# A graph-attention kernel: the scores lag two items behind the expansion in two layers, and the softmax chain moves by one slot on three engines

## What was changed

In the first two layers TensorE scores item i - 2 instead of i - 1 in slot i; the scores of items 14 and 15 fall in slots 0 and 1 of the next group, and the wait for the relu stands ahead of the expansion. The logits' last matmul and their copy move from slot 0 to slot 1 in those layers. In all layers TensorE's four later links of the chain move from slots 2, 4, 6, 8 to 3, 5, 7, 9, ScalarE's from 2, 6, 7 to 3, 7, 8, and VectorE's first three from the ends of steps 0, 1, 2 to the ends of steps 1, 2, 3. VectorE's fourth, which waits for m_ready, moves from the end of step 3 to step 4, behind that step's two adds and ahead of its Dm and multiply. The multiply of step 4 still waits for the exponentials, and the rescaling (ScalarE slot 9, VectorE step 5) stays.

```diff
 # ScalarE
-                        if second and i == 0:
+                        if second and i == (1 if l < 2 else 0):
                             act.wait_ge(logits_done, up(logits_done))
...
-                        if second and i == 2:
+                        if second and i == 3:
                             act.wait_ge(ends_turned, up(ends_turned))
...
-                        if second and i == 6:
+                        if second and i == 7:
                             act.wait_ge(dif_turned, up(dif_turned))
...
-                        if second and i == 7:
+                        if second and i == 8:
                             act.wait_ge(drop_ready, up(drop_ready))
 # TensorE
                         freed = i % 4 == 0 and (late or (second and i > GI // 2))
+                        older = i - 2 if i >= 2 else GI + i - 2
+                        if l < 2 and (first if i >= 2 else second):
+                            pe.wait_ge(relu_done, up(relu_done))
                         if first and l < 2:
                             expand(i, freed)
-                        if second and i == 0:
-                            if l < 2:
-                                pe.wait_ge(relu_done, up(relu_done))
-                                score(GI - 1)
+                        if second and (i == 2 if l < 2 else i == 1 and not first):
+                            pe.wait_ge(logits_copied, up(logits_copied))
+                        if l < 2 and (first if i >= 2 else second):
+                            score(older)
+                        if second and i == (1 if l < 2 else 0):
                             pe.wait_ge(lin_ready, up(lin_ready))
                             nc.tensor.matmul(pL[:, 0:P], lin[:], ident[:],
                                              start=False, stop=True).then_inc(logits_done, 1)
-                        if first and l < 2 and i > 0:
...
-                            pe.wait_ge(relu_done, up(relu_done))
-                            score(i - 1)
...
-                            if i == 2:
+                            if i == 3:
                                 pe.wait_ge(scan_done, up(scan_done))
...
-                            if i == 4:
+                            if i == 5:
                                 pe.wait_ge(carry_ready, up(carry_ready))
...
-                            if i == 6:
+                            if i == 7:
                                 pe.wait_ge(dif_ready, up(dif_ready))
...
-                            if i == 8:
+                            if i == 9:
                                 pe.wait_ge(fx_ready, up(fx_ready))
 # VectorE
+                        if second and s == 4:
+
+                            dve.wait_ge(m_ready, up(m_ready))
...
+                            v.tensor_scalar(fr[0:1, 1, 0:H], fr[0:1, 0, 0:H], 0.0, None, ALU.min).then_inc(drop_ready, 1)
+                            v.tensor_copy(by_head(end_row[:, 0])[:, :, 0], by_head(Fout)[:, :, GI]).then_inc(flags_free, 1)
                         at = weighed(2 * s, b, second, late)
...
-                        if second and s == 0:
+                        if second and s == 1:

                             dve.wait_ge(logits_ready, up(logits_ready))
...
-                        if second and s == 1:
+                        if second and s == 2:

                             dve.wait_ge(rows_ready, up(rows_ready))
...
-                        if second and s == 2:
+                        if second and s == 3:

                             dve.wait_ge(carry_turned, up(carry_turned))
...
-                        if second and s == 3:
-
-                            dve.wait_ge(m_ready, up(m_ready))
...
```

More of the change, by code:

```diff
@@ L936, in edge_pe @@
                 up, settle, state = tally()
-                settled = {3: wg_done, 5: relu_done, 7: scan_done, 9: carry_ready, 10: dif_ready, 11: dt_ready, 12: fx_ready, 13: lin_ready,
+                settled = {2: wg_done, 5: relu_done, 7: scan_done, 9: carry_ready, 10: dif_ready, 11: dt_ready, 12: fx_ready, 13: lin_ready,
                            14: logits_copied}
@@ L994, in body @@
                                              start=False, stop=True).then_inc(logits_done, 1)
-                        if first and l < 2 and i > 0:
-                            if second and i == 1:
-                                pe.wait_ge(logits_copied, up(logits_copied))
-                            pe.wait_ge(relu_done, up(relu_done))
-                            score(i - 1)
-                        if second and not first and i == 1:
-                            pe.wait_ge(logits_copied, up(logits_copied))
                         if first and l == 2:
@@ L1339, in body @@
                                 v.memset(end_row[:], -BIG).then_inc(edge_done, 1)
+                        if second and s == 4:
+                            dve.wait_ge(m_ready, up(m_ready))
+                            mh = me[:, 0:HG].rearrange("p (h i) -> p h i", h=H)
+                            link(v.tensor_tensor(fr[0:1, 0, 0:H], by_head(end_row[:, 0])[:, :, 0], mh[0:1, :, 0], ALU.subtract))
+                            if l < 2:
+                                v.tensor_tensor(G[:, c, :, D + 4:ROW], mh.rearrange("p h i -> p i h"),
+                                                last_items[:, bass.ds(k0 - GI, GI)].unsqueeze(2).to_broadcast([P, GI, 4]), ALU.mult)
+                            linked()
+                            v.tensor_scalar(fr[0:1, 1, 0:H], fr[0:1, 0, 0:H], 0.0, None, ALU.min).then_inc(drop_ready, 1)
+                            v.tensor_copy(by_head(end_row[:, 0])[:, :, 0], by_head(Fout)[:, :, GI]).then_inc(flags_free, 1)
                         at = weighed(2 * s, b, second, late)
```

## What the kernel has to compute

```python
xl = (x @ Wl).reshape(n, H, C)
xr = (x @ Wr).reshape(n, H, C)
e = jax.nn.leaky_relu(xl[src] + xr[dst], NEG_SLOPE)
logits = jnp.einsum('ehc,hc->eh', e, att)
m = jax.ops.segment_max(logits, dst, num_segments=n)
ex = jnp.exp(logits - m[dst])
denom = jax.ops.segment_sum(ex, dst, num_segments=n)
alpha = ex / (denom[dst] + 1e-16)
msg = xl[src] * alpha[:, :, None]
out = jax.ops.segment_sum(msg, dst, num_segments=n)
return out.reshape(n, H * C) + b
...
# third layer: the logits are sums of one number of the source and one of the target
e = leaky_relu(s1[:, src] + s2[:, dst], ALPHA)
```

## Where the time went without the edit

| what | value |
|---|---|
| time, median of 3 runs (lowest to highest) | 4640.77 us (4634.67 to 4642.28) |
| profiled execution, its time and its span | 4637.82 us, 4635.7 us |
| TensorE matmul / weight load, busy in the span | 86% / 71% |
| VectorE / GpSimd / ScalarE, busy in the span | 70% / 60% / 27% |
| TensorE matmul busy, 400 to 1450 us (first layer's edges) | 1029.23 of 1050 us |
| TensorE matmul busy, 2000 to 3100 us (second layer's edges) | 1078.22 of 1100 us |
| TensorE matmul busy, 3300 to 4450 us (third layer's edges) | 834.58 of 1150 us |
| VectorE busy in the same three stretches | 727.27, 762.05, 916.88 us |
| granted TensorE clock in the same three stretches | 1.00, 1.00, 0.88 |

### Its profile

One profiled execution on the slowest core, in us unless ns is written; L12 is line 12 of the kernel. 1 busy time (PEld: TensorE's weight loads), 2 busy tenths in 40 slices (PEclk: granted clock), 3 DMA queues, 4 the chain that ended last, 5 costly groups with the idle time before them and its releaser, 6 DMA issues. The chain is left out here.

```text
span 4635.7 us, 118018 instructions
## 1 busy us (share of the span) xinstructions
PE 3995.8 (86%) x31866; PEld 3302.6 (71%) x31867; DVE 3245.2 (70%) x8270; ACT 1259.4 (27%) x4244; POOL 2800.4 (60%) x2917
## 2 busy tenths in 40 slices
PE   2899999999999798999999999995667777777776
PEld 1688888888888677888888888884545555555544
DVE  4756667666666764666767666667568888888885
ACT  1633333333333264333333333322311111111103
POOL 2676666666666324666666666652177777777750
PEclk9999999999999999999999999998978988988887
DMA  2344444444444223444444444433454554544433
GB/s 61 108 125 113 108 113 108 112 109 113 108 113 108 57 70 106 109 113 108 113 108 112 111 110 113 108 91 97 147 137 135 141 136 134 139 134 135 131 92 109
DMA packets 333887, 520.92 MB, mean 112 GB/s; under 512 B 152887, under 2 KB 219617, under 8 KB 333809
## 3 DMA queue, kind: packets, MB, share of 16 engines
q0 software_dynamic: 120320, 338.39, 27.9%
q1 hardware_dynamic: 213489, 181.58, 13.2%
HBM read 484.14 MB, written 35.46 MB: 112 GB/s over the span
## 5 line engine op out<-in xcount | busy, mean ns | idle before, releaser
L628 POOL DMA_INDIRECT gathered<-table,idx x2496 | 2615.5, 1048 | 1189.2 <-issue 665.8
L1027 PE MATMUL pS<-gathered,Dm 128*128 128x264 f32 x4992 | 1698.9, 425 | 294.6 <-DVE gathered L1350 290.7
L1329 DVE TENSOR_TENSOR acc_mem<-acc_mem,pS 128x264 f32 x2496 | 1057.5, 424 | 378.5 <-DVE acc_mem L1329 223.9
L775 ACT ACTIVATE reluT<-pZ 128x256 f32<-128x256 f32 x1664 | 636.8, 383 | 1642.9 <-PE pZ L976 1516.0
L1027 PEld LDWEIGHTS pS<-gathered,Dm 128*128 128x128 f32 x4992 | 805.7, 202 | 376.5 <-DVE gathered L1350 369.8
L970 PEld LDWEIGHTS pZ<-DT,x 128*128 x9984 | 848.9, 99 | 283.2 <-issue 9.3
L970 PE MATMUL pZ<-DT,x 128*128 128x128 bf16 x9984 | 1026.1, 220 | 8.8 <-DVE DT L1294 8.8
L981 PE MATMUL pL<-reluT,attpad 128*128 128x128 f32 x6656 | 1021.7, 276 | 1.3 <-ACT reluT L775 1.3
L976 PE MATMUL pZ<-ident,gathered 128*128 128x128 f32 x3328 | 931.6, 280 | 13.0 <-DMA gathered<-table,idx 13.0
L981 PEld LDWEIGHTS pL<-reluT,attpad 128*128 128x128 f32 x6656 | 885.5, 193 | 2.0 <-ACT first_row L772 1.8
L1350 DVE TENSOR_TENSOR gathered<-gathered 128x512 f32<-128x512 f32 x1248 | 856.0, 686 | 0.0
(11 more groups left out here) (188 smaller groups left out, 3453.4 us busy)
## 6 DMA issues: line engine op xcount, KB each, us to landing
DT<-rel_dram SPq DMA_DIRECT2D x156, 512.0 KB
gathered<-table,idx POOLq DMA_INDIRECT x2496
flags<-flag_dram SPq DMA_DIRECT2D x832, 32.0 KB
span_row<-flag_dram SPq DMA_DIRECT2D x1664, 0.1 KB
table<-xls SPq DMA_DIRECT2D x147, 132.0 KB, 2.0
gathered<-table SPq DMA_DIRECT2D x98, 132.0 KB, 2.1
gathered<-in_x SPq DMA_DIRECT2D x98, 128.0 KB, 2.1
hx_dram<-gathered SPq DMA_DIRECT2D x49, 128.0 KB, 1.7
```

The lines of the kernel that those rows point to most:

```text
L628: nc.gpsimd.indirect_dma_start(out=G[:, b, i, :], out_offset=None, in_=tab[l], in_offset=bass.IndirectOffsetOnAxis(ap=idx[:, b, i:i + 1], ...
L775: nc.scalar.activation(reluT[:, i % 4, :], z_slot(i), ACT.Relu).then_inc(relu_done, 1)
L1027: nc.tensor.matmul(pS[:, i % 4, 0:ROW], Dm[:, i % 8, :], G[:, at[0], at[1], :], start=True, stop=True).then_inc(seg_done, 1)
L1329: link(v.tensor_tensor(acc_at(n), acc_at(n), pS[:, n % 4, 0:ROW], ALU.add))
```

## Expected

TensorE was taken to set the pace in the first two layers, GpSimd in the third; about 28 us more in the former and 5 us back in the latter gave 4664 us, range 4625 to 4685.

## Timing with the edit

Slower: a run takes 0.67% more time than it did.

The changed kernel takes 4672.29 us (median of 8 runs, 4670.69 to 4677.01), the kernel before beside it 4641.62 us (8 runs). The ratio is 1.0067, with a 95% interval of 1.0056 to 1.0078: slower by about 31 us. The profiled execution spans 4670.0 us, where that of before spans 4635.7.

A forecast was written before the change was run, and what follows sets the result against it.

The forecast's parts named there:

- The wait in front of slot 8: First two layers: about 2.45 us of work follows slot 7's load where the slot allows 1.46, a wait of 1.0 us.
- its four terms: After slot 7's load: 0.73 us until VectorE's fourth link begins, the link 0.4, Dm 0.60, the multiply 0.69.
- the claim that the longer lag brings almost nothing: First two layers: scores never wait for the relu in a way worth naming, so their longer lag alone gives almost nothing.
- The net of new wait and old waits: First two layers: 1.1 us less 0.8, or 0.3 us a group, over some 100 groups about 28 us more.
- the new wait: First two layers, slot 8: 1.0 us in every group, 1.1 with the restart of TensorE's pipeline.
- The two old waits: First two layers, weighted sum waiting for VectorE's multiply: 0.67 us a group, some 0.8 with restart; about half in slot 4.
- The third layer: GpSimd is the pace, filling 580 of 600 us; VectorE's waits for the chain get shorter; 5 us expected back.
- its 20.5 us of waits: Third layer: what GpSimd's work leaves of 600 us, the most that could come back, some 40 us over the layer.

## Looking back

### Why the prediction was right, and where two of its terms were wrong

**The outcome and its cause.** The change costs 30.7 us of 4641.62 (ratio 1.0067, interval 1.0056 to 1.0078). Two things make it up. In the first two layers the second transpose moved from slot 6 to slot 7, while its exponentials are still needed by slot 8's weighted sum; TensorE's idle time ahead of the weighted sums rose from 10.5 to 15.3 us in 400 us, and a group from about 25.54 to 25.72 us. In the third layer GpSimd's gathers set the pace, and they grew from 1.025 to 1.082 us in the mean, because more of them now begin while VectorE is in a multiply, or in the one-hot tile Dm right behind the moved link, and then wait for it (208 against 117 in a multiply, at 1.30 us instead of an undisturbed 0.945). With the third layer's links put back alone the kernel took 4662.45 us beside 4642.13, so some 20 us are the first two layers' and some 10 the third's. (By the two traces the edges of the first two layers lost 15.9 us and those of the third 17.3.)

**The wait in front of slot 8, forecast: right.** The step was that 2.45 us of work would follow slot 7's load where the slot allows 1.46 (its four terms, 0.73, 0.4, 0.60 and 0.69, add up to 2.42). The trace of after shows 2.49 us between the loads of slots 7 and 8. With only VectorE's Dm taken out from behind its fourth link in those layers, the group fell by 0.60 us, Dm's length, to 25.12, and the kernel took 4613.61 us. That run kept the scores two items behind and the logits in slot 1, so these cost nothing that counts, and without its waits a group takes 24.7 us in either kernel; the claim that the longer lag brings almost nothing also held, as the scores' waits for the relu were 1.3 us in the whole kernel before.

**Its size: the term was too large.** The net of new wait and old waits was put at 0.3 us a group and 28 us in all. It was 0.16 to 0.19 us a group, 15.9 us over the two stretches of edges, 19.4 up to the third layer's first logits. In the new wait the restart of TensorE's pipeline was counted on top, at 1.1 us in all, but the whole lengthening of the slot was 2.49 less 1.46 us, 1.03, of which the weight load was idle for 0.95. The two old waits, of slots 4 and 8, had lengthened their slots by 0.51 and 0.34 us, 0.85 where 0.8 was put down.

**The third layer: the wrong sign.** The step was that GpSimd is the pace there, that the shorter chain could therefore give back at most its 20.5 us of waits in 600 us, and that 5 us would come. That GpSimd is the pace was right, and VectorE's waits did get shorter (18.4 to 0.6 us for the maximum, in 600 us). What failed is the unspoken part: that a gather's length stays as it is. It rose by 57 ns in the mean, 47 us over the layer's 816 gathers, of which 29 us came back because GpSimd waited less between them. When the third layer's multiply took its second input from PSUM in both kernels, the mean gathers came out alike (0.996 and 0.992 us) and the changed kernel's third layer was the shorter one (1070.1 against 1084.2 us). So it is the long gathers, and not the moved chain, that made the layer longer; of the 14 us a part may be the granted TensorE clock, which was 0.94 there against 0.90.

The two errors, 28 forecast where about 20 came and 5 gained where 10 or more were lost, partly cancel: 8 us too many in the first two layers, 15 or more too few in the third. That the forecast of 4664 us came within some 8 us is in part luck.

**Still open.** Why the new order puts VectorE's multiplies onto the starts of gathers (208 of 813 against 117) is not explained. They do not meet at random: in 48 of 51 groups of the kernel after a gather begins either 0.02 to 0.04 us after the start of step 4's Dm or 0.54 to 0.56 us ahead of it, where in the kernel before these distances are spread, from 0.96 us ahead to 1.23 behind. A gather that begins in a multiply ends at a fixed time from the multiply's start, so each such meeting sets the place of the next gathers; that this makes the fixed places is likely and was not tested. That the longer gathers are due to the order of the third layer's links, and not to when the layer starts, is shown: with the layer starting 60 us earlier the mean gather stayed at 1.083 us, with the links put back it was 1.027. Dm ahead of the link in the first two layers and the old links in the third were not run together.

### What to carry to other kernels

When links of a chain are moved later to relieve the waits in between, look for the consumer that did not move: the sum of the last transpose, the exponential and all that the consuming engine has placed in front of the use must still fit. Take out of that line what depends on nothing in it; moving one 0.6 us instruction ahead of the link turned a loss of 31 us into a gain of 28. And a pacing engine's instruction length is not a constant: compare it by what the other engines do at its start before taking it as a floor.

### What the runs showed of the hardware

A gather's instruction on GpSimd took 0.94 to 0.95 us undisturbed. If it began 0.05 to 0.45 us after VectorE had started a multiply with both inputs in SBUF (and VectorE started no Dm or DT before it ended), it took 1.28 us in the mean before and 1.31 after; with the second input from PSUM, 0.95 in both kernels (97 gathers in the kernel before, 129 in the changed one). In the kernel after all 166 of these gathers ended 1.49 to 1.52 us after the multiply's start, wherever in it they had begun: 0.56 us and an undisturbed gather. Gathers that began up to 0.15 us ahead of a multiply took 0.95 us (45 before, 21 after). So a gather waits at its start, for what is left of the multiply. Gathers that began 0.05 to 0.45 us after the start of a Dm, also of two inputs in SBUF, took 1.20 to 1.30 us in the mean in the two kernels and in the same two with the input from PSUM. VectorE's add, with one input in PSUM, shows no such effect: gathers that began so after the start of an add took 0.95 us (230 before, 176 after).

The Trainium skill, SBUF — State Buffer, "Who interferes with whom", says that a VectorE instruction with two SBUF inputs contends with a GpSimd instruction that reads SBUF, and that one with at most one such input, outside the modes that use two ports, does not. The traces agree: 1.31 us against 0.95 with the one input moved. The same section infers that a tensor_tensor, as this multiply is, does not stall the making of a DMA's descriptors on GpSimd; here the gather's instruction on GpSimd, which takes its indices from SBUF, did get longer by 0.3 us. Whether it is the reading of the indices that waits no run here shows.
